# Second unit table in four groups, five tiles' finishing begun in the unit loop

## The edit

The second table's units come in four groups instead of two: those that complete tiles 0 to 2 (after 21 units), 0 to 4 (27), 0 to 6 (35), and the rest (39). This takes one more count, in iteration 2, and arrays of 32 segments instead of 16. The first three tiles take the place of the first four in the first table's order. Finishing begins at unit 26 and tiles 0 to 4 are started in the loop; the rows of tiles 3 to 6 are loaded when the units that complete them are through, and only those of tile 7 wait for the last unit. The order behind the loop changes to match.

```diff
     ROUND = 1.5 * 2.0 ** 23
     A_STEPS = 66
     A_POOL_STEPS = 16
-    EARLY = 4
+    SEEN = 3
+    KNOWN = 7
+    INSIDE = 5
+    SEGS = (2, 4)
     FULL = 5
     U = 2 * P
     CAP = B * P
     NU = 2 * NT * T // U + E - 1
     FULL_UNITS = -(-(2 * NT * FULL - E * (U - 1)) // U)
     NUS = (FULL_UNITS, NU - FULL_UNITS)
-    EARLY_UNITS = 2 * NT * EARLY // U + E - 1
+    SEEN_UNITS = max(2 * NT * SEEN // U + E - 1, FULL_UNITS + E)
+    FULL_AT = 2 * NT * FULL // U + E - 1
+    KNOWN_AT = 2 * NT * KNOWN // U + E - 1
     UNUSED = E * B * P
     RW = D + 16
     PR = 8
     XD, OD, KD = 5, 6, 8
-    FIRST_FINAL = EARLY_UNITS + 5
+    FIRST_FINAL = SEEN_UNITS + 5
     FINAL_STEP = 3
     PADS = 4 * TB + 1
     CREDIT = 16
...
 
             def load_rows(t):
 
-                n = t % 4
+                need(sp, y_summed, t - 3)
                 for a, buffer in enumerate((zb[t], yb[t])):
                     first = B * P * a + NT * t
                     sp.dma_start(buffer, ys[first:first + NT, :].rearrange("(b p) d -> p b d", p=P)
-                                 ).then_inc(yrow_in[n], 16)
+                                 ).then_inc(yrow_in[t % 4], 16)
+
+            def all_sent(end):
+
+                for n in range(end - OD, end):
+                    sent_by(sp, n)
 
             def store_tile(t):
 
...
             for j in range(NUS[0], NU):
                 load_unit(j)
                 if j == FIRST_FINAL + 4:
-                    for n in range(EARLY_UNITS - OD, EARLY_UNITS):
-                        sent_by(sp, n)
-                if 0 <= j - FIRST_FINAL - 4 < EARLY:
-                    load_rows(j - FIRST_FINAL - 4)
-            for t in range(2):
-                store_tile(t)
-            for n in range(NU - OD, NU):
-                sent_by(sp, n)
-            for t in range(4, T):
-                load_rows(t)
-            for t in range(2, T):
+                    all_sent(SEEN_UNITS)
+                    load_rows(0)
+                if j == FIRST_FINAL + 6:
+                    load_rows(1)
+                if j == FIRST_FINAL + 9:
+                    load_rows(2)
+            all_sent(FULL_AT)
+            load_rows(3)
+            load_rows(4)
+            store_tile(0)
+            store_tile(1)
+            all_sent(KNOWN_AT)
+            load_rows(5)
+            load_rows(6)
+            store_tile(2)
+            all_sent(NU)
+            load_rows(7)
+            for t in range(3, T):
                 store_tile(t)
             for n in range(4):
                 sp.wait_ge(stored[n], 16 * 2)
...
                 if 0 <= t < T and n == 0:
                     add_beta(t)
                 t, n = divmod(j - FIRST_FINAL + 1, FINAL_STEP)
-                if 0 <= t < EARLY - 1 and n == 0:
+                if 0 <= t < INSIDE - 1 and n == 0:
                     center(t)
                 t, n = divmod(j - FIRST_FINAL - 3, FINAL_STEP)
-                if 0 <= t < EARLY - 2 and n == 0:
+                if 0 <= t < INSIDE - 2 and n == 0:
                     finish(t)
-            center(EARLY - 1)
-            finish(EARLY - 2)
-            finish(EARLY - 1)
             center(4)
+            finish(3)
             center(5)
             center(6)
             finish(4)
+            finish(5)
             center(7)
-            finish(5)
             finish(6)
             finish(7)
 
...
             def route_last(n):
 
                 if n == 0:
+                    pe.wait_ge(count_read, 3)
                     turn_tile(T - 1)
                 elif n == 1:
                     score_experts(T - 1)
...
                 up(j, owner_of[j])
                 if j + 2 < NU:
                     turn_over(j + 2)
+                if j == 2:
+                    count(KNOWN)
                 if 3 <= j < 7:
                     route_last(j - 3)
                 if j > 0:
...
                 if j > 0:
                     unit_out(j - 1)
                 t, n = divmod(j - FIRST_FINAL, FINAL_STEP)
-                if 0 <= t < EARLY and n == 2:
+                if 0 <= t < INSIDE and n == 2:
                     normalise(t)
-                if 0 <= t - 2 < EARLY and n == 0:
+                if 0 <= t - 2 < INSIDE and n == 0:
                     normalise_again(t - 2)
             unit_out(NU - 1)
-            normalise(EARLY - 1)
-            normalise_again(EARLY - 2)
-            normalise_again(EARLY - 1)
             normalise(4)
+            normalise_again(3)
             normalise(5)
             normalise(6)
             normalise_again(4)
+            normalise_again(5)
             normalise(7)
-            normalise_again(5)
             normalise_again(6)
             normalise_again(7)
 
...
                 settle()
                 dve.tensor_copy(spot_u[:, t % 2], spot[:]).then_inc(spot_ready, 1)
 
-            def count_units(n, of, added):
+            def count_units(n, *numbers):
 
                 dve.wait_ge(count_psum, n)
-                dve.tensor_scalar(of[:], PS[:, 6, 0:E], 1.0 / U, added - 0.5 + 0.5 / U, ALU.mult, ALU.add).then_inc(count_read, 1)
+                for of, added in numbers:
+                    last = dve.tensor_scalar(of, PS[:, 6, 0:E], 1.0 / U, added - 0.5 + 0.5 / U, ALU.mult, ALU.add)
+                    if of is not numbers[-1][0]:
+                        step(last)
+                last.then_inc(count_read, 1)
                 dve.wait_ge(count_read, n)
-                step(dve.tensor_scalar(of[:], of[:], ROUND, -ROUND, ALU.add, ALU.add))
-                settle()
-                step(dve.scalar_tensor_tensor(of[:], run_first[:], -float(P) / U, of[:], ALU.mult, ALU.add))
-                settle()
+                settle()
+                for of, added in numbers:
+                    step(dve.tensor_scalar(of, of, ROUND, -ROUND, ALU.add, ALU.add))
+                settle()
+                for of, added in numbers:
+                    step(dve.scalar_tensor_tensor(of, run_first[:], -float(P) / U, of, ALU.mult, ALU.add))
+                settle()
+
+            AT_ALL = (U - 1.0) / U
 
             def mark_seen():
 
-                count_units(1, seen, (U - 1.0) / U)
+                count_units(1, (seen[:], AT_ALL))
 
             def table_parts(g):
 
                 n = NUS[g]
-                return unit_no[:, 0:n], owner[:, 0:n], wrapped[:, 0:n], in_use[:, 0:n], row_f[:, 0:n], past[:, 0:n, :]
+                return (unit_no[:, 0:n], owner[:, 0:n], wrapped[:, 0:n], in_use[:, 0:n], row_f[:, 0:n],
+                        pasts_at[g].rearrange("p (n s) -> p n s", n=n))
 
             def per_unit_no(numbers, g):
 
-                return numbers.unsqueeze(2).broadcast_to((P, NUS[g], 2 * E))
+                return numbers.unsqueeze(2).broadcast_to((P, NUS[g], SEGS[g] * E))
 
             def per_unit(ap, g):
 
-                return ap.unsqueeze(1).broadcast_to((P, NUS[g], 2 * E))
+                return ap.unsqueeze(1).broadcast_to((P, NUS[g], SEGS[g] * E))
 
             def reach_ends(g):
 
                 numbers, own, more, used, rows, pasts = table_parts(g)
-                step(dve.tensor_tensor_scan(ends[:], ones[:, 0:2 * E], lens[:], 0.0, ALU.mult, ALU.add))
-                settle()
-                step(dve.tensor_tensor(pasts, per_unit_no(numbers, g), per_unit(ends[:], g), ALU.is_ge))
-                step(dve.tensor_tensor(starts[:], ends[:], lens[:], ALU.subtract))
+                s = slice(0, SEGS[g] * E)
+                step(dve.tensor_tensor_scan(ends[:, s], ones[:, s], lens[:, s], 0.0, ALU.mult, ALU.add))
+                settle()
+                step(dve.tensor_tensor(pasts, per_unit_no(numbers, g), per_unit(ends[:, s], g), ALU.is_ge))
+                step(dve.tensor_tensor(starts[:, s], ends[:, s], lens[:, s], ALU.subtract))
                 settle()
                 step(dve.tensor_reduce(own, pasts, AX.X, ALU.add))
-                step(dve.scalar_tensor_tensor(rows_from[:], starts[:], -float(U), rows_from[:], ALU.mult, ALU.add))
+                step(dve.scalar_tensor_tensor(rows_from[:, s], starts[:, s], -float(U), rows_from[:, s], ALU.mult, ALU.add))
 
...
 
             def count_full():
 
-                count_units(2, units, 0.0)
+                count_units(2, (units[:], 0.0), (levels[:, 2], AT_ALL))
+
+            def count_known():
+
+                count_units(3, (levels[:, 3], AT_ALL))
 
             def schedule_full():
 
...
                 find_rows(0)
                 write_table(0)
 
-                step(dve.tensor_scalar(done[:], starts[:], -1.0, float(NUS[0]), ALU.mult, ALU.add))
+                step(dve.tensor_scalar(done[:], starts[:, 0:2 * E], -1.0, float(NUS[0]), ALU.mult, ALU.add))
                 settle()
                 step(dve.tensor_scalar(done[:], done[:], 0.0, None, ALU.max))
                 settle()
-                step(dve.tensor_tensor(done[:], done[:], lens[:], ALU.min))
-                settle()
```

(88 more changed lines are left out.)

## What the kernel has to compute

```python
x = layernorm(x + attention(x))            # quantised weights, 16 heads
x = layernorm(x + cross_attention(ctx, x)) # 16 heads
logits = x @ Wr.T + br                     # 8 experts
top_v, top_i = top_k(logits, 2); top_w = softmax(top_v)
tgt2 = sum over the two experts of top_w * (relu(x @ W1.T + b1) @ W2.T + b2)
y = layer_norm(x + tgt2) * gamma + beta
out = layernorm(y)
```

## Baseline

| | |
|---|---|
| time, median of 3 runs | 672.19 us (668.97 to 674.91) |
| span of the profiled execution | 669.9 us |
| TensorE busy | 529.9 us, 79% of the span |
| VectorE busy | 514.1 us, 77% |
| GpSimd busy | 486.4 us, 73% |
| ScalarE busy | 460.6 us, 69% |
| from 634 us to the end | TensorE 0, VectorE 24.7, ScalarE 15.4, GpSimd 11.7 us busy |

### Profiler output for the unedited kernel

One profiled execution on the slowest core, in us unless ns is written; L12 is line 12 of the kernel. 1 busy time (PEld: TensorE's weight loads), 2 busy tenths in 40 slices (PEclk: granted clock), 3 DMA queues, 4 the chain that ended last, 5 costly groups with the idle time before them and its releaser, 6 DMA issues.

```text
span 669.9 us, 19684 instructions
## 1 busy us (share of the span) xinstructions
PE 529.9 (79%) x6500; PEld 432.0 (64%) x6500; DVE 514.1 (77%) x1549; ACT 460.6 (69%) x987; POOL 486.4 (73%) x668
## 2 busy tenths in 40 slices
PE   1699999999997567888798888987789999998200
PEld 0288878887887455666576665655478889876200
DVE  3888898889884567687868989888769756677584
ACT  4987898989866455777748677775455555667435
POOL 5798878887878455665679899895577888777542
PEclk9799999999999767999959999988799999999755
DMA  6922112112223443444400110000322333451332
GB/s 168 256 23 25 23 23 27 22 22 23 25 39 94 165 158 143 182 191 161 155 30 23 42 36 20 28 20 29 100 84 67 111 90 86 139 161 51 103 98 63
DMA packets 108116, 55.43 MB, mean 83 GB/s; under 512 B 70624, under 2 KB 98848, under 8 KB 108032
## 3 DMA queue, kind: packets, MB, share of 16 engines
q1 hardware_dynamic: 98992, 25.46, 17.4%
q10 hardware_dynamic: 4496, 19.02, 7.3%
q0 software_dynamic: 4544, 9.84, 4.2%
HBM read 21.25 MB, written 33.05 MB: 81 GB/s over the span
## 4 chain that ended last, share of the span: by engine, by line
PE 32%; DVE 24%; ACT 15%; issue 14%; POOL 8%; DMA 3%; DVEq 1%; SPq 1%; ACTq 0%; POOLq 0%
PE PS L1037 7%; POOL prod L795 3%; PE PS L1148 3%; ACT W_raw L1628 3%; ACT prod L1636 3%; DVE W_raw L2322 2%; PE PS L1247 2%; DVE bn L1911 2%; PE PS L1159 2%; PE PS L1339 2%; PE PS L1356 2%; PE PS L1358 1%; DVE PS L1966 1%; PE PS L1357 1%; DVE m L2213 1%
## 5 line engine op out<-in xcount | busy, mean ns | idle before, releaser
L1037 PE MATMUL PS<-prod,ident 128*128 128x144 f32 x1024 | 133.9, 289 | 7.1 <-DVE hctx L1943 6.8
L1037 PEld LDWEIGHTS PS<-prod,ident 128*128 128x128 f32 x1024 | 128.0, 191 | 14.9 <-issue 9.7
L795 POOL TENSOR_TENSOR prod<-prod,v 128x2048 f32<-128x2048 f32 x32 | 117.5, 3673 | 13.9 <-ACT prod L1453 13.9
L2213 DVE TENSOR_REDUCE m<-PS 128x8 f32<-128x1024 f32 x64 | 77.8, 1216 | 25.8 <-PE PS L1159 25.7
L922 POOL DMA_INDIRECT ys<-W_raw,ids x78 | 76.5, 981 | 25.6 <-issue 19.2
L1159 PE MATMUL PS<-prod 49*128 49x128 bf16 x1024 | 65.8, 233 | 27.3 <-issue 13.2
L862 POOL DMA_INDIRECT xs<-Y,spot_u x64 | 64.0, 1000 | 22.7 <-issue 14.4
L2322 DVE SCALAR_TENSOR_TENSOR W_raw<-PS,W_raw 128x512 f16<-128x512 f32 x78 | 52.1, 688 | 35.9 <-ACT W_raw L1693 33.2
L1966 DVE TENSOR_REDUCE PS<-pair_sq 128x128 f32<-128x1024 f32 (+1 forms) x44 | 74.8, 1700 | 1.9 <-ACT pair_sq L1518 1.8
L1628 ACT ACTIVATE W_raw<-PS 128x1024 f32<-128x1024 f32 x64 | 65.8, 1028 | 12.4 <-PE PS L1164 12.3
L1159 PEld LDWEIGHTS PS<-prod 49*128 49x128 bf16 x1024 | 41.8, 101 | 46.8 <-issue 18.7
(11 more groups left out here) (326 smaller groups left out, 1536.4 us busy)
## 6 DMA issues: line engine op xcount, KB each, us to landing
xs<-pad ACTq DMA_DIRECT2D x16, 1152.0 KB, 4.6
Y<-xs SPq DMA_DIRECT2D x39, 144.0 KB
W_raw<-in_L_ffn_W_dram SPq DMA_DIRECT2D x1, 2048.0 KB
shuffle<-hctx SPq DMA_DIRECT2D x32, 64.0 KB, 3.0
Y<-shuffle SPq DMA_DIRECT2D x32, 64.0 KB, 1.8
cs<-in_ctx_dram SPq DMA_DIRECT2D x8, 256.0 KB, 3.6
W_raw<-ys SPq DMA_DIRECT2D x8, 256.0 KB, 3.9
pair_sq<-ys SPq DMA_DIRECT2D x8, 256.0 KB, 3.7
```

Of the source, the lines that this page charges most:

```text
L795: pool.tensor_tensor(rows[:, :, 0:D].rearrange("p t (d h) -> p t d h", d=HD), a.broadcast_to((P, H, HD, H)), v.broadcast_to((P, H, HD, H)) ...
L1037: last = pe.matmul(PS[:, 6, 0:TC], ident[:], prod2[:, i % 2, TC * t:TC * (t + 1)], start=(t == 0), stop=(t == H - 1))
L2213: dve.tensor_reduce(half_heads(m2[:], a), banks(a).rearrange("p r (g t) -> p r g t", t=P), AX.X, ALU.max).then_inc(max_done, 1)
```

## A guess before measuring

Late in the kernel VectorE and ScalarE, not TensorE, were taken to set the time. The terms -7.7 + 2 + 1.3 + 0.3 gave about -4 us: 668.0 us, between 662.5 and 673.5.

## Timing with the edit

The kernel now needs 0.64% less time.

The changed kernel takes 667.61 us (median of 12 runs, 665.03 to 670.49) against 671.94 us (12 runs, 667.83 to 675.60): ratio 0.9936, 95% interval 0.9908 to 0.9964, so faster by 0.4% to 0.9%, some 4.3 us. The profiled execution is the fastest of the twelve (665.03 us, span 663.3), and its unit loop began 2.2 us earlier than in the trace of before.

What follows compares the result with a forecast made beforehand.

Steps and rivals of the forecast that it cites:

- three costs in the unit loop: In the unit loop: finishing begun two units earlier 2 us, larger second table 1.3, extra count and new table operations 0.3.
- The tail, forecast -7.7 us: Behind the last unit: VectorE has work from 630.44 instead of 637.69, seven blocks remain; last statistics some 7.7 us earlier.
- a wait for ScalarE at the last tile: Behind the loop: VectorE still owes a wait for ScalarE before the last tile; no separate size given.
- What set the old start: Behind the old loop: four tiles' finishing on VectorE starts at 637.69 us, once the last units' rows have come back.
- Finishing two units earlier, forecast +2 us: In the loop: units cost 4.21 us with finishing, 3.16 before it; two more such units add about 2 us.
- The wider table, forecast 1.3 + 0.3 us: Four table passes on VectorE: 1.7 us more, counted as 1.3; extra count and the second table's new operations 0.3.
- The risk named, 678 us by late rows inside the loop: In the loop: five waits of 2 us for rows hold all units behind them, 678 us; slower by over 1%: 0.09.

## Review

### Why the prediction was right in its total, and where its terms were not

The forecast was 668.0 us, a fall of about 4 us made of a tail shorter by 7.7 us and three costs in the unit loop of 3.6 us together. Measured were 667.61 us against 671.94. The total held to 0.4 us, and that is in part luck: several of its terms were off, to both sides.

**The main cause.** The kernel is faster because rows of the late tiles now lie in the buffers before the last unit is scattered, so that VectorE, whose list sets the time behind the loop, can work on them without a wait for their transfer. With only the loading of tiles 5 and 6 put back behind the last scatter, everything else as changed, the kernel took 671.78 us, 1.0006 of the time before (0.9973 to 1.0038): VectorE stood 4.06 us waiting for tile 5's rows. The tail, from VectorE's last operation for the last unit to the last statistics, is 8.2 us shorter in the changed kernel (38.6 to 30.4). Of that, 4.15 us go with those rows. A block is half of a tile's finishing on VectorE, about 3.0 us; 2.2 us go with having seven blocks there instead of eight, 3.0 us less some 0.8 in which VectorE has nothing to do before the last tile's second half. The remaining 1.8 us lie at the start: tile 3's second half is no longer between the last unit and the late tiles. Up to 1.1 us of these 1.8 are TensorE's clock in the one trace of before (told at the end): with the old order behind the loop and the clock full in the last unit, the tail took 37.5 us. A kernel with the early rows but only four tiles begun in the loop kept the gain: 664.65 us, 0.9926 of the time before (0.9898 to 0.9954).

**The tail, forecast -7.7 us, measured -8.2: right in its sum, with two parts off.** The start behind GpSimd's last scatter, seven blocks, and a wait for ScalarE at the last tile all came. But the start was forecast 7.2 us earlier (630.44 instead of 637.69) and came 6.0 us earlier, counted from the last unit: VectorE's next operation needs the root that GpSimd computes behind that scatter, and so begins 1.1 us after the scatter's end (631.99 to 633.08). With one block of 2.9 us saved, the forecast of 7.7 leaves some 2.4 us for the wait before the last tile; it was 0.8. The two errors cancelled.

**What set the old start: wrong.** The prediction said that the finishing of the late tiles began once the rows of the last units had come back. In the trace of before, that operation follows at once on tile 3's last step, which had waited until 637.52 us for GpSimd's root; it starts at 637.60 without a wait for a transfer. The rows had been asked for from 631.76 us on. In the kernel with tile 3 inside the loop and tile 5's rows still late, such rows were asked for at 634.20 and used at 638.11, 3.9 us later; so before they were there at about 635.7, an estimate, hidden behind tile 3's work. In that kernel the start came 12.9 us after the last unit instead of 14.7. The sum did not suffer, as the change took away both waits.

**Finishing two units earlier, forecast +2 us, measured +1.3.** Two more units at the slower pace do cost what they should, and a little more: from unit 26 to the last unit the changed kernel takes 48.9 us (575.51 to 624.42), and a kernel with the new table that finishes as before, from unit 28, takes 46.4. But in that kernel the loop from unit 28 on also fell, from 41.3 to 40.0 us. Part of this is the shorter first group of units, 21 instead of 23: the first tile's rows were asked for 8.0 us ahead of their use, where before it was 3.2 us before VectorE was ready for them, and the wait was gone. The rest, 0.8 us, lies two units later, at a wait of 1.31 us for GpSimd's root, which that kernel lacks and the changed one has again (1.24 us); what decides it was not tested. The prediction had the wait of 0.85 us for rows in hand, and only as a risk that might grow. In the changed kernel VectorE adds the first tile's rows at 577.04 us, directly behind the operation before (576.96), and no wait for rows is listed in the loop.

**The wider table, forecast 1.3 + 0.3 us, measured 2.2 to 2.8.** The passes were sized well: 1.03 us for twice the entries instead of 0.59, four times. The failing step was to count 1.3 instead of the full 1.7, with no reason given for the discount. Nearly nothing was taken up elsewhere: units 6 to 9, where the table is written, take 13.5 us instead of 11.4, and the nineteen units behind them 60.8 instead of 61.1. In four kernels with the new table units 6 to 9 take 13.5 us each time, units 0 to 9 take 36.4 to 37.0 us and not 34.3, and units 9 to 28 never less than 60.7. The passes account for 1.8 of these 2.2 us; the other 0.4, in the second table's remaining operations and a little idle time, were not taken apart. The passes lie where VectorE was idle for only 0.5 of 11.4 us. The extra count in iteration 2 cost nothing by itself: in the kernel with the new table that finishes as before, units 0 to 6 take 22.9 us, as before. What makes the same units 0.3 to 0.6 us longer in the other three stays open.

**The risk named, 678 us by late rows inside the loop,** did not come: rows asked for inside the loop were there in time, tiles 5 and 6 too.

### What to carry to other kernels

Look for the work behind a loop that waits for the loop's last result though it needs only part of it; an order of the loop that completes those parts early is worth the length of the wait, here 8.2 us of tail for 3.8 us in the loop, in one trace of each kernel. An operation's start behind a loop is read from its own bracket and from the row before it: in an engine that works its list in order, the wait that holds it may belong to other work ahead of it. What is put where an engine has next to no idle time is paid in full, and what is put into its wait is nearly free: with tiles 4 and 5 both summed in VectorE's wait behind the loop, and a wait for the root of 0.61 us instead of 2.92, the tail was only 0.6 us longer although more finishing was left to it.

### What the runs showed of the hardware

Small VectorE operations on two inputs last until GpSimd's add of a 128x512 tile has ended, where the two overlap. In the kernel before, in the timelines of the two engines:

```profile
527.39 1.40 DVE L2307 SCALAR_TENSOR_TENSOR w_rows<-Y 128x2 f32<-128x2 f32 x1
...
```
```profile
527.48 1.28 POOL L936 TENSOR_TENSOR prod<-X,bet 128x512 f32<-128x512 f32 x1
```

An operation that takes 0.15 us elsewhere lasted until GpSimd's add ended (528.79 and 528.76), and unit 12 came 1.5 us late. After the change it was another one:

```profile
556.69 1.88 DVE L2341 TENSOR_TENSOR ids<-Y,unused_ids 128x2 int32<-128x2 int32 x1
...
```
```profile
557.26 1.28 POOL L953 TENSOR_TENSOR prod<-X,bet 128x512 f32<-128x512 f32 x1
```

It ended at 558.57, the add at 558.54. In the next one of this kernel GpSimd is recorded first:

```profile
563.87 0.93 DVE L2339 SCALAR_TENSOR_TENSOR w_rows<-Y 128x2 f32<-128x2 f32 x1
...
```
```profile
563.50 1.28 POOL L953 TENSOR_TENSOR prod<-X,bet 128x512 f32<-128x512 f32 x1
```

In the traces of the five kernels 16 such small operations overlap this add, and all 16 end 0.03 us after it; the 128x512 operations that overlap it, which read one input from PSUM, take 0.69 us as elsewhere. The Trainium skill, "SBUF — State Buffer", sections "Who interferes with whom" and "Summary: rules for kernel authors", says that a VectorE instruction with two SBUF inputs contends with a GpSimd instruction that reads SBUF, and that the second to issue is blocked until the first finishes. The traces agree with the block until the end. On the order they agree in 11 of the 16 cases; in the other five, the first two above among them, GpSimd's start is recorded after that of the VectorE operation, but its spans are rough.

TensorE's clock in the last unit differed from trace to trace. The windows around its 26 matmuls (us, PE, PEld, DVE, ACT, POOL busy, clock, DMA share, GB/s), of before:

```profile
622.90:627.00 4.10, 3.07 (x26) 2.69 (x26) 3.31 (x22) 0.18 (x1) 1.91 (x3) 0.58 0.26 81
```

and of the kernel with the new table that finishes as before, in the old order:

```profile
621.60:626.00 4.40, 1.96 (x26) 1.63 (x26) 3.35 (x22) 0.63 (x2) 2.11 (x4) 1.00 0.24 74
```

At a granted clock of 0.58, a mean of its two levels (1.2 and 2.4 GHz), they took 3.07 us, and at 1.00 (2.4 GHz) 1.96. In the stretch before, TensorE had been busy 2.36 of 4.90 us in the one and 2.10 of 4.60 in the other, so these rows do not tell why. With the full clock that kernel's last scatter ended 6.4 us after VectorE's last unit operation instead of 7.5, and its tail was 1.1 us shorter; no part of its edit bears on the last unit's matmuls, so this is put down to the clock. The changed kernel had the full clock as well and got nothing from it, as GpSimd's list shows. Before, the last two scatters waited for the last unit's results (first row); after the change GpSimd had itself fallen behind, by a wait for tile 3's statistics among other things (second row), and its last scatters followed each other without a wait for results and ended 7.6 us after the last unit all the same.

```profile
628.20 0.95 POOL L922 DMA_INDIRECT ys<-W_raw,ids  x1 [2.60 <-ACT W_raw L1709]
```
```profile
619.08 1.04 POOL L945 TENSOR_TENSOR rstd<-ve,half 128x4 f32<-128x4 f32 x1 [2.42 <-DVE ve L1942]
```
